# Rotary projections four heads at a time, rope tables ahead of the key loop, and bf16 sums of squares in a fused attention and MLP layer

## What was changed

Four things are changed. (1) The rotary queries are made for four heads at once: the columns of the rotary weight are reordered on the host, so that one matmul gives 128 output rows, the even elements of four heads, and another the odd ones; the tables of stage A get 128 rows, with the 32 frequencies copied to four groups of partitions by four small transfers ahead of the first big load; the rope runs on 128 partitions, and its float32 result is stored by GpSimd's queue, eight transfers for each group. (2) The 64 rotary key rows are made by one set of 16 matmuls with 64 output rows in place of two sets with 32. (3) All eight key tables are built ahead of the loop of stage B. (4) The squares and the vector of ones are bf16 in place of float32.

```diff
-                    i = ten.matmul(pst[:], ones_c[:], sqb[u][:],
+                    i = ten.matmul(pst[:], ones_cb[:], sqb[u][:],
...
+        s_init.wait(gps)
+        for g_ in range(4):
+            i = gps.dma_start(ifq128[32 * g_:32 * g_ + 32, 0:1], ifq[:])
+            s_if.inc(i, 16)
...
-            for h in range(NH):
-                sl = h % 3
-                for tt in range(2):
-                    u = tt % 2
-                    s_ppe[0].wait(ten)
+            for g4 in range(4):
+                sl = g4 % 2
+                for half, dst in ((0, qpe_e), (1, qpe_o)):
+                    u = 0
+                    s_ppe[u].wait(ten)
                     s_wr[sl].wait(ten)
-                    for g in range(2):
-                        for rc in range(NRC):
+                    for rc in range(NRC):
+                        for bk in range(2):
                             i = ten.matmul(
-                                ppe[:, g * 512:(g + 1) * 512],
-                                wr_sl[sl][:, rc * DR + g * 32: rc * DR + g * 32 + 32],
-                                qc_bf[:, rc * TOK + tt * 512: rc * TOK + tt * 512 + 512],
+                                ppe[u][:, bk * 512:bk * 512 + 512],
+                                wr_sl[sl][:, rc * 256 + half * 128:
+                                          rc * 256 + half * 128 + 128],
+                                qc_bf[:, rc * TOK + bk * 512:
+                                      rc * TOK + bk * 512 + 512],
                                 start=(rc == 0), stop=(rc == NRC - 1))
...
                     s_rope.wait(sca)
-                    s_ppe[0].inc(sca.activation(qpe_f[u][:], ppe[:], AF.Copy))
+                    s_ppe[u].inc(sca.activation(dst[:], ppe[u][:], AF.Copy))
+                if g4 + 2 < 4:
+                    load_wr(g4 + 2)
+                s_ppe[0].wait(vec)
+                s_ppe[1].wait(vec)
+                s_rope.wait(vec)
+                s_spq.wait(vec)
+                for bk in range(2):
...
+                    s_rope.inc(vec.tensor_tensor(rpe[:, sl_], rtmp[:],
+                                                 rtmp2[:], ALU.subtract))
...
+                s_rope.wait(gps)
+                for hh in range(4):
+                    h = 4 * g4 + hh
+                    i = gps.dma_start(qspp[h][0:32, :],
+                                      rpe[32 * hh:32 * hh + 32, :])
+                    s_spq.inc(i, 16)
+                    i = gps.dma_start(qspp[h][32:64, :],
+                                      rpo[32 * hh:32 * hh + 32, :])
+                    s_spq.inc(i, 16)
...
+            for c_ in range(8):
+                build_tables_chunk(kpos(c_),
+                                   cosk_all[:, c_ * 512:(c_ + 1) * 512],
+                                   sink_all[:, c_ * 512:(c_ + 1) * 512], scrB)

             for kb in range(8):
...
-                for g in range(2):
-                    for dc in range(NDC):
-                        i = ten.matmul(
-                            pkr[:, g * 512:(g + 1) * 512],
-                            wkr_sb[:, dc * DR + g * 32: dc * DR + g * 32 + 32],
-                            xk[sl][:, dc * 512:(dc + 1) * 512],
-                            start=(dc == 0), stop=(dc == NDC - 1))
+                for dc in range(NDC):
+                    i = ten.matmul(
+                        pkr[:], wkr_sb[:, dc * DR: dc * DR + 64],
+                        xk[sl][:, dc * 512:(dc + 1) * 512],
+                        start=(dc == 0), stop=(dc == NDC - 1))
...
-                build_tables_chunk(kpos(kb), cosk1[:], sink1[:], scrB)
                 s_xkf[sl].wait(sca)
                 s_ropeB.wait(sca)
-                s_krB.inc(sca.activation(krr[:], pkr[:], AF.Copy))
+                s_krB.inc(sca.activation(krr[:, 0:512], pkr[0:32, :],
+                                         AF.Copy))
+                s_krB.inc(sca.activation(krr[:, 512:1024], pkr[32:64, :],
+                                         AF.Copy))
```

More of the change, by code:

```diff
@@ L99, in build_nc @@
         ones_c = sb("ones_c", [128, 1], F32)
+        ones_cb = sb("ones_cb", [128, 1], BF16)
         masksb = sb("masksb", [128, 512], F32)
@@ L150, in build_nc @@
         s_init.inc(gps.memset(ones_c[:], 1.0))
+        s_init.inc(gps.memset(ones_cb[:], 1.0))
         s_init.inc(gps.memset(negpi[:], -PI))
@@ L164, in build_nc, with mk_tb_scratch, build_tables_chunk @@
         stT = ExitStack()
-        ptb = stT.enter_context(nc.psum_tensor("ptb", [32, 512], F32))
+        ptb = stT.enter_context(nc.psum_tensor("ptb", [128, 512], F32))
         stQ = ExitStack()
-        cosq = stQ.enter_context(nc.sbuf_tensor("cosq", [32, TOK], F32))
-        sinq = stQ.enter_context(nc.sbuf_tensor("sinq", [32, TOK], F32))
+        cosq = stQ.enter_context(nc.sbuf_tensor("cosq", [128, TOK], F32))
+        sinq = stQ.enter_context(nc.sbuf_tensor("sinq", [128, TOK], F32))
+        ifq128 = stQ.enter_context(nc.sbuf_tensor("ifq128", [128, 1], F32))
         posq_sb = stQ.enter_context(nc.sbuf_tensor("posq_sb", [1, TOK], F32))
-        def mk_tb_scratch(stx, tag):
+        def mk_tb_scratch(stx, tag, rows=32):
             return (stx.enter_context(
-                        nc.sbuf_tensor(f"tbred{tag}", [32, 512], F32)),
+                        nc.sbuf_tensor(f"tbred{tag}", [rows, 512], F32)),
                     stx.enter_context(
-                        nc.sbuf_tensor(f"tbo{tag}", [32, 512], F32)),
+                        nc.sbuf_tensor(f"tbo{tag}", [rows, 512], F32)),
                     stx.enter_context(
-                        nc.sbuf_tensor(f"tbk{tag}", [32, 512],
+                        nc.sbuf_tensor(f"tbk{tag}", [rows, 512],
                                        mybir.dt.int32)),
                     stx.enter_context(
-                        nc.sbuf_tensor(f"tbf{tag}", [32, 512], F32)))
-        def build_tables_chunk(prow, cos_dst, sin_dst, scr):
+                        nc.sbuf_tensor(f"tbf{tag}", [rows, 512], F32)))
+        def build_tables_chunk(prow, cos_dst, sin_dst, scr, ifq_ap=None,
+                               rows=32):
             tbred, tbo, tbk, tbf = scr
+            if ifq_ap is None:
+                ifq_ap = ifq[:, 0:1]
             s_init.wait(ten)
             s_tb.wait(ten)
-            s_tb.inc(ten.matmul(ptb[:], ones_r[:, 0:32], prow,
+            s_tb.inc(ten.matmul(ptb[0:rows, :], ones_r[:, 0:rows], prow,
                                 start=True, stop=True))
             s_tb.wait(vec)
-            s_tb.inc(vec.tensor_scalar(tbred[:], ptb[:], ifq[:, 0:1], 0.0,
+            s_tb.inc(vec.tensor_scalar(tbred[:], ptb[0:rows, :], ifq_ap, 0.0,
                                        ALU.mult, ALU.add))
@@ L223, in build_tables_chunk @@
                 s_tb.inc(sca.activation(dst, dst, AF.Sin))
-        scrQ = mk_tb_scratch(stQ, "Q")
+        scrQ = mk_tb_scratch(stQ, "Q", rows=128)
         i = syn.dma_start(posq_sb[:], pos)
         s_hw.inc(i, 16)
+        s_if = pswd()
+        s_init.wait(gps)
+        for g_ in range(4):
+            i = gps.dma_start(ifq128[32 * g_:32 * g_ + 32, 0:1], ifq[:])
+            s_if.inc(i, 16)
+        s_if.wait(vec)
         s_hw.wait(vec)
@@ L232, in build_nc @@
                                cosq[:, c * 512:(c + 1) * 512],
-                               sinq[:, c * 512:(c + 1) * 512], scrQ)
+                               sinq[:, c * 512:(c + 1) * 512], scrQ,
+                               ifq_ap=ifq128[:, 0:1], rows=128)
         with ExitStack() as stA:
@@ L244, in build_nc @@
             qc_bf = sbA("qc_bf", [128, NRC * TOK], BF16)
-            sqb = [sbA(f"sqA{i}", [128, 512], F32) for i in range(2)]
+            sqb = [sbA(f"sqA{i}", [128, 512], BF16) for i in range(2)]
             wu_sl = [sbA(f"wuA{i}", [128, NRC * 128], BF16) for i in range(3)]
-            wr_sl = [sbA(f"wrA{i}", [128, NRC * DR], BF16) for i in range(3)]
+            wr_sl = [sbA(f"wrA{i}", [128, NRC * 256], BF16) for i in range(2)]
             stg_n = [sbA(f"stgn{i}", [128, 512], BF16) for i in range(2)]
[L249 to L252, removed]
+            qpe_e = sbA("qpe_e", [128, TOK], F32)
+            qpe_o = sbA("qpe_o", [128, TOK], F32)
+            rpe = sbA("rpeA", [128, TOK], F32)
+            rpo = sbA("rpoA", [128, TOK], F32)
+            rtmp = sbA("rtmpA", [128, 512], F32)
+            rtmp2 = sbA("rtmpA2", [128, 512], F32)
             psA = lambda n, s: stA.enter_context(nc.psum_tensor(n, s, F32))
@@ L256, in build_nc @@
             pbc = psA("pbcA", [128, 512])
-            ppe = psA("ppeA", [32, 1024])
+            ppe_ = psA("ppeA0", [128, 1024])
+            ppe = [ppe_, ppe_]
             s_ldx = pswd()
@@ L261, in build_nc @@
             s_wu = [pswd() for i in range(3)]
-            s_wr = [pswd() for i in range(3)]
+            s_wr = [pswd() for i in range(2)]
             s_wuf = [psem() for i in range(3)]
-            s_wrf = [psem() for i in range(3)]
```

(104 more changed lines are left out.)

## The computation

```python
q_c = _rms_norm(x @ wq_down.T, q_norm_w)                 # rank 1536
q_nope = (q_c @ wq_up.T).reshape(bs, seq_len, NH, D_NOPE)
q_pe = (q_c @ wq_rope.T).reshape(bs, seq_len, NH, D_ROPE)
kv_c = _rms_norm(x @ wkv_down.T, kv_norm_w)              # rank 512
k_rope_shared = (x @ wk_rope.T).reshape(bs, seq_len, 1, D_ROPE)
cos, sin = _rope_cos_sin(seq_len, D_ROPE)
q_pe = _apply_rope(q_pe, cos, sin)     # o1 = x1*c - x2*s, o2 = x1*s + x2*c
k_rope_shared = _apply_rope(k_rope_shared, cos, sin)
...
# scores, causal softmax, P @ V, output projection, layer norm, MLP, layer norm
```

## The kernel as it stood

| | |
|---|---|
| time, median of 3 runs | 4352.54 us (4344.44 to 4392.63) |
| the profiled execution | 4362.28 us; span of its slowest core 4361.2 us |
| spans of the 8 cores | 4295.8 to 4361.2 us |
| TensorE busy | 3369.1 us (77%) |
| VectorE busy | 1546.4 us (35%) |
| ScalarE busy | 885.3 us (20%) |
| chain that ended last | TensorE 66%, VectorE 11%, DMA 11% |

### Profiler output for the unedited kernel

The page is one execution under the profiler, slowest core; times in us unless marked ns, Lnnn a source line. Parts: engine busy times, 40 slices in busy tenths (PEclk is TensorE's granted clock), DMA queues, the critical chain, the costliest instruction groups (busy, mean ns, idle before and its releaser), DMA issues.

```text
span 4361.2 us, 41796 instructions; the slowest of 8 cores (4295.8 to 4361.2 us)
## 1 busy us (share of the span) xinstructions
PE 3369.1 (77%) x15226; PEld 1428.8 (33%) x15226; DVE 1546.4 (35%) x2223; ACT 885.3 (20%) x1040; POOL 305.7 (7%) x352
## 2 busy tenths in 40 slices
PE   2668746655778787878758648999999999999983
PEld 0223312212234333424323103444444444444430
DVE  2113524443645555555631331212212222122144
ACT  1111111111545454454530100000000000000010
POOL 0000000000000000000001001111011111111100
PEclk9989978887578667766768878999999999999996
DMA  8043242211442535352458145586495674955801
GB/s 115 0 58 43 25 65 40 49 31 23 83 69 57 97 68 91 55 99 50 80 133 115 10 58 56 61 79 71 46 98 73 62 86 53 93 68 49 97 1 77
DMA packets 736504, 281.71 MB, mean 65 GB/s; under 512 B 686897, under 2 KB 716081, under 8 KB 736178
## 3 DMA queue, kind: packets, MB, share of 16 engines
q0 software_dynamic: 422736, 179.59, 35.3%
q1 hardware_dynamic: 313570, 99.45, 11.5%
HBM read 348.99 MB, written 18.87 MB: 84 GB/s over the span
## 4 chain that ended last, share of the span: by engine, by line
PE 66%; DVE 11%; DMA 11%; issue 5%; ACT 4%; another core or an unknown queue 1%; SPq 1%; DVEq 0%; ACTq 0%; POOL 0%; POOLq 0%
PE pdnE L1278 12%; PE pgE L1235 10%; PE puE L1243 10%; DMA Pt<-P 4%; PE ppeA L404 4%; PE pOC L874 4%; PE paC L801 3%; PE paC L805 3%; PE pdD L1041 3%; PE paC L739 3%; PE paC L712 2%; PE pkvB L527 2%; DVE smx L832 2%; DMA wgE<-sg 2%; PE pqcA L312 2%
## 5 line engine op out<-in xcount | busy, mean ns | idle before, releaser
L1235 PE MATMUL pgE<-x1b,wgE 128*128 128x512 bf16 x2304 | 530.8, 384 | 29.5 <-DMA wgE<-sg 28.1
L1243 PE MATMUL puE<-x1b,wuE 128*128 128x512 bf16 x2304 | 525.1, 381 | 9.6 <-DMA wuE<-su 9.6
L1278 PE MATMUL pdnE<-O_sb,wdE 128*128 128x512 bf16 x2304 | 503.6, 382 | 23.9 <-issue 23.9
L801 PE MATMUL paC<-K,qnC 128*128 128x512 bf16 x576 | 299.4, 520 | 180.2 <-ACT S L818 124.5
L1254 DVE CAST usE<-puE 128x512 bf16<-128x512 f32 x144 | 99.7, 692 | 868.8 <-ACT gsE L1250 509.1
L1250 ACT ACTIVATE gsE<-pgE 128x512 bf16<-128x512 f32 x144 | 86.0, 597 | 1416.7 <-PE puE L1243 1212.3
L832 DVE TENSOR_REDUCE smx<-S 128x1 f32<-128x4096 f32 (+7 forms) x128 | 326.8, 2553 | 18.6 <-DVE S L825 6.6
L1235 PEld LDWEIGHTS pgE<-x1b,wgE 128*128 128x128 bf16 x2304 | 227.3, 99 | 310.9 <-issue 46.6
L1278 PEld LDWEIGHTS pdnE<-O_sb,wdE 128*128 128x128 bf16 x2304 | 226.0, 98 | 301.5 <-issue 34.5
L1243 PEld LDWEIGHTS puE<-x1b,wuE 128*128 128x128 bf16 x2304 | 226.2, 98 | 285.4 <-issue 16.8
L765 ACT ACTIVATE P<-S,smn 128x4096 bf16<-128x4096 f32 (+7 forms) x128 | 283.3, 2213 | 162.2 <-DMA Pt<-P 155.6
(11 more groups left out here) (186 smaller groups left out, 2651.5 us busy)
## 6 DMA issues: line engine op xcount, KB each, us to landing
wgE<-sg POOLq DMA_DIRECT2D x64, 512.0 KB, 8.0
wuE<-su POOLq DMA_DIRECT2D x64, 512.0 KB, 8.6
wdE<-sd POOLq DMA_DIRECT2D x64, 512.0 KB, 17.5
xkB<-xf POOLq DMA_DIRECT2D x8, 2048.0 KB, 13.9
xsum<-xo SPq DMA_DIRECT2D x1, 8192.0 KB, 45.0
woD<-wo POOLq DMA_DIRECT2D x16, 512.0 KB, 8.7
out<-xsum SPq DMA_DIRECT2D x1, 8192.0 KB, 22.0
wqd_sb<-wqd POOLq DMA_DIRECT2D x1, 6144.0 KB, 69.1
```

The source lines that it names most:

```text
L801: ten.matmul(pa[w][:, bk * 512:bk * 512 + 512], qn_sl[u][:, qc0:qc0 + 128], K2[:, hh * S + o: hh * S + o + 512], start=True, stop=False)
L1235: i = ten.matmul(pg[w][:], wg_sl[sl][:, dc * 128:(dc + 1) * 128], x1b[:, dc * TOK + tt * 512: dc * TOK + tt * 512 + 512], start=(dc == 0), ...
L1243: i = ten.matmul(pu[w][:], wu_sl[sl][:, dc * 128:(dc + 1) * 128], x1b[:, dc * TOK + tt * 512: dc * TOK + tt * 512 + 512], start=(dc == 0), ...
L1278: i = ten.matmul(pdn[w][:], wd_sl[dsl][:, oc * 128:(oc + 1) * 128], h_buf[:, ic2 * TOK + tt * 512: ic2 * TOK + tt * 512 + 512], start=(ic2 ...
```

## Forecast, written ahead of the run

Where the change acts, time was taken as a chain of waits through three engines, TensorE running in order; 122 (rotary queries) + 102 (keys) + 18 - 8 = 234 us off 4352.5 gives about 4118 us, 8 times in 10 between 4085 and 4165.

## On the chip

The edit saved 5.0% of the run time.

The ratio of the kernel after to the kernel before is 0.9501 (95% interval 0.9454 to 0.9549), so it is 5.0% faster; of the 4352.54 us that makes about 4135 us. The medians are 4228.61 us after (4126.79 to 4468.36) and 4357.78 us before (4342.90 to 4687.69).

What follows compares the result with a forecast made beforehand.

Steps and rivals of the forecast that it cites:

- Rotary queries: Q rope stage: 768 matmuls become 192, 225.0 us becomes about 93; 132 saved, less about 10 for TensorE's clock.
- A cycle of four heads: Q rope: 8.1 us of vector operations, eight spills at 1.02 us each, about 2 us to land; about 20 us.
- The 10 us set aside for the clock: Q rope: about 10 us of the saving lost if TensorE's clock falls in the gaps.
- Stage B (the keys): Key stage: about 195 us saved in the loop, 93 us new for tables ahead of it; net 102.
- The tables ahead of the loop: Ahead of key loop: eight tables in series, about 16 us each, 128 in all; a 35.35 us load hides part, 93 new.
- The rotary key projection: Key loop: the rope projection halves, 6.91 to 3.5 us, saving 27 us.
- The tables out of the loop: Key loop: the angle table, about 15.4 us, leaves all eight iterations, saving 123 us.
- 20 us for slow matmuls: Key loop: some 20 us of slow matmuls after each gap, counted in the saving of about 195.
- The bf16 sums of squares: Key loop: each takes about 0.25 instead of 1.02 us, four times an iteration, saving 25 us.
- The sums of squares of the rank projection (stage A): Stage A: 24 x 0.77 = 18 us saved.
- the later start: Stage A: the replicated frequencies hold the first big load back by about 8 us.
- The slower end: 32 serial spills at 7 us each, loads hold key loop, tables cost 93: 4485 us; slower by over 1%: 0.02.

## Looking back

### Why the time came within the range, and which terms were wrong

The main cause: the rotary projection of the queries ran 768 matmuls one behind the other, each filling 32 of 128 output rows and taking as long (24 in 5.36 us) as one that fills all 128. Four heads at once need 192, and the stage fell from 222.9 to 87.0 us, 136 of the 232 us by which the mean span fell. With the wide matmuls simply repeated four times, and all other work as in the change, the stage took 194.9 us; with the whole stage put back to one head at a time and the other parts kept, the kernel was only 1.9% (1.2 to 2.6) faster than before. The forecast was 4118 us (4085 to 4165); the measured ratio of 0.9501 makes 4135 of 4352.5. That it came so close is in part luck: the terms of the sum, 234 us in all, measured 212 (136 + 66.5 + 15 - 5), the rotary queries giving 14 more than forecast and the key stage 36 less, and some 20 us came from stages that no term spoke of.

- **Rotary queries, 122 us forecast, 136 measured: the size right, the cycle wrong.** A cycle of four heads was forecast at about 20 us and took 19.7, but not for the reason given. I had the stores at 1.02 us of issue each and the next rope waiting for them, some 10 us of the cycle. They were issued in 0.50 us each and ran beside the matmuls; the cycle is eviction of the even rows, matmuls of the odd rows, their eviction, rope (8.7 us). The two evictions and the odd matmuls, 6.9 to 8.2 us because TensorE had idled and was granted 0.50 of its clock at first, are the 10 us that I had left out. That the two errors cancelled is luck. The 10 us set aside for the clock measured 7.0 and lie inside the 19.7.
- **Stage B (the keys), 102 us forecast, 66 measured: mis-sized.** Of its terms:
  - The tables ahead of the loop, 8 x 16 less the 35 us that a load hides, 93 us forecast as new time: 91.6 measured to the first key matmul, but the eighth table is not done by then. To the first eviction of a key block, which waits behind it, it is 100 (42.2 us from the load issue before, 142.6 after). A table took 17.1 us. A little too small.
  - The rotary key projection, "halves, 6.91 to 3.5 (27 us)": wrong step, 7.5 us measured with that alone put back. The matmuls did halve (3.64 us) and were on the chain before, but the root and the reciprocal of the norm ran right beside them, and were nearly as long. I took the whole length of what stood on the chain as the saving, and did not look at what would stand there next.
  - The tables out of the loop, "about 15.4 us" each, 123 in all: 142.5 measured with the tables put back, too little this time. Besides their own length they held up two evictions, forced the root's function table to be loaded again in each iteration, and went with a lower clock (0.61 granted in a table's stretch). I had put 20 us for slow matmuls beside it, so the sum of 143 came out, though the evictions and the load were not in it.
  - The bf16 sums of squares, 25 us: 18.7 measured, since 0.38 us stays where I had put 0.25.
  - Put back one at a time, the three parts inside the loop come to 168.7 us, but the loop lost only 158.1. By the traces, most of the difference is the load of the root's function table. Beside two narrow sets of key matmuls it cost nothing (below); with the single set it stands on the chain, about 1.2 us an iteration, and building the tables ahead is then credited with taking it away. So with the tables still in the loop the single set and the bf16 squares together shortened it by only 15.6 us (420.2 to 404.6), less than the squares alone are worth without the tables.
- **Building the tables ahead, as a whole,** gave 54 us net (142.5 less inside, 88.9 more ahead), most of what stage B gained; my sum had 123 - 93 = 30 for it, or 50 with the slow matmuls.
- **The sums of squares of the rank projection (stage A)**, 18 us forecast, 15 measured; **the later start**, 8 forecast, 5 measured. Right.
- **The slower end**, 32 stores at 7 us each in series and loads that hold the key loop, did not come: eight stores were issued within 4.0 us, and on the slowest core TensorE waited for no load inside the key loop.

Why the saving on the key projection vanished is seen in the kernel before, in the timeline of its slowest core from 702 to 712 us:

```profile
703.40 7.07 PE L551 MATMUL pkrB<-xkB,wkr_sb 128*32 128x512 bf16 x32
...
704.50 1.28 ACT L564 ACT_TABLE_LOAD   x1 [2.10 <-DVE stB L561]
705.79 0.63 ACT L564 ACTIVATE stB<-stB 1x512 f32<-1x512 f32 x1
706.52 3.34 DVE L566 RECIPROCAL stB<-stB 1x512 f32<-1x512 f32 x1 [2.10 <-ACT stB L564]
...
710.40 1.12 PE L569 MATMUL pbcB<-stB,ones_r 1*128 1x512 f32 x2
```

The matmuls ended at 710.47, the reciprocal at 709.86. While the tables stay in the loop, only 0.6 us of an iteration can be saved there. With the tables gone the load of 1.28 us (ACT_TABLE_LOAD) goes too: from the last sum of squares to the broadcast it then took 6.9 us with two sets, bound by the matmuls, and 5.3 with one, bound by the root and the reciprocal. The load's price agrees with the Trainium skill, "ScalarE: Activation LUTs", section "What ACT_TABLE_LOAD costs", which measures about 1283 ns. The further drain of about 1380 ns that it adds to each switch does not show here: the root begins at 705.79, 0.01 us after the load ends. ScalarE had idled for 2.10 us before this load, which could hide a drain; but at the first switch of attention in the same trace the load starts at 1102.65, right behind a copy of scores that ends at 1102.63, and the next function at 1103.95. So the measurement decides against it.

What this leaves open: of the 232 us by which the mean span fell, some 20 stand in stages that the change does not touch. No run took them apart. They are of the size by which these stages vary: the same plain queries took 102.5 us on average with the change and 107.4 in the run with four narrow matmuls in place of one wide one.

### What to carry to other kernels

A matmul that filled 32 of 128 output rows took as long here as one that fills all (24 in 5.36 us either way), as long as all wrote the same 32 rows; look for rows to put beside it (other heads, or even and odd halves), and count passes that follow one another, not instructions. Before a term is taken off the chain of waits, ask the timeline which path runs beside it and ends next: only the gap between the two is saved (0.6 of the 3.4 us here), and two changes that shorten parallel paths pay fully only together. A serial chain of small vector operations inside a loop can cost more than its length, through what queues behind it on the same engines and through the clock: 15.4 us of table lengthened an iteration by about 20. Ahead of the loop the same table cost 17.1 us, less what a load hid (36 us of the eight).

### What was not expected of the hardware

Four matmuls with 32 output rows each, written to four different groups of 32 rows of the same accumulator, ran in the time of one: 96 in 5.32 us, against 24 in 5.36 us for matmuls with 128 rows, and against 24 in 5.36 us before, where all wrote the same 32 rows. The Trainium skill, "TensorE: Matmul & The Clock Gate", section "Part 3: Packing small matmuls — row/col tiling", says that matmuls whose outputs lie at different groups of 32 partitions run concurrently in the array, with 2.38 times measured for three. The trace agrees and shows 4.0 times for four (96 x 5.36/24 = 21.4 us against 5.32).

TensorE's clock fell within a short stage: after 4.56 us of idle time the granted clock was 0.50 (1.2 GHz) for 5 us, and a block took 7.84 us in place of 5.34. Two blocks back to back, with 1.4 us between them, were granted 1.00.
